# Gated linear attention layer on 8 cores: the head norm's scale moved from the scan to the output projection

## The chip, the cores and the metric

The kernel runs on all 8 cores of one Trainium2 chip. Each core computes one of the 8 sequences (4096 positions, width 1024) alone; nothing is exchanged. The metric is the device time of the slowest core in microseconds.

## What is computed

One layer in two parts, each followed by a layer norm of the residual sum. The first is gated linear attention with 4 heads (key width 256, value width 512), the second a gated feed-forward part with a shift by one position. The change touches the first:

```python
q = heads(x @ Wq, DK) * scale
k = heads(x @ Wk, DK)
v = heads(x @ Wv, DV)
gk = heads(log_sigmoid(x @ gk_w1 @ gk_w2 + gk_b2) / 16, DK)
o = _gla_scan(q, k, v, gk)          # S = S*exp(g_t) + k_t v_t ; o_t = q_t S
g = (x @ Wg).reshape(B, L, 4, 512)
rms = o * rsqrt(mean(o * o, axis=-1) + EPS)
o = rms * g_norm_w * (g * sigmoid(g))
x = layernorm(x + o.reshape(B, L, 2048) @ Wo)
```

The factor `rsqrt(mean(o * o) + EPS)` is one number for each position and head.

## The kernel before

Three phases run one after the other, each over 16 tiles of 256 positions. A1 makes the projections and the scan and writes the scaled scan output to memory (`orms`, bf16). A2 computes the gate, multiplies, projects with Wo, adds the residual, norms and writes `ybuf`. B is the feed-forward part. The weights of a phase lie in one large buffer (`arena`) that is loaded anew for each phase, by the SP queue behind the last write of the phase before.

Every engine works through its own list in the order in which the Python code emits groups (`S.group`, lines 59 to 83). A group names the buffers it reads and writes; from these the scheduler derives waits on one semaphore per engine. VectorE and ScalarE also wait for their own earlier groups. So a group that waits holds back all that is emitted behind it on its engine.

A1, one tile (`emit_a1_tile`): the gate matmuls (L294, L301) and ScalarE's Exp (L306), V (L315, copied out at L322), Q (L348), K (L364), transposes (L388), and then the heads. For head h TensorE computes the masked scores (L438), the state update (L453) and the output (L471 and L478) into `PO[h % 2]`, 128 partitions of value columns by 4 x 256 positions. VectorE masks the scores (L444 to L447), updates the state (L460) and casts it for two heads later (L485). ScalarE squares the output into `SQ1` (L489). The sum over the value columns lies across partitions, so it is made by matmuls with a column of ones. That is `scan_tail(h)`, emitted one head later: row sums into one row of 256 (L408), Ln and Exp on ScalarE for the power of -1/2 (L413, L417), a matmul that spreads the row over 128 partitions (L420), a copy out of PSUM (L423), and the multiplication that writes the output buffer `ot` (L425). The tails of heads 2 and 3 stand in a row at the end of the tile, before the next tile's L294.

A2, one tile (`emit_a2_tile`): 16 blocks of gate columns in four quarters of 32 matmuls (L543). Each quarter goes through ScalarE's Silu into half of `F1` (L550), through VectorE's scaling (L554) and, by two quarters, into the product with `ot` (L562). Then the output projection: 64 matmuls (L574), 32 for each half tb of the positions, into `PO[tb]`, in two groups by halves of the contraction. L583 adds the residual x and sums, L588 squares and sums, `emit_ln_tail` makes mean and reciprocal deviation in 17 small VectorE operations (L602 to L629) and writes Y (L634) from `F1`. The next tile's first two gate quarters need only PSUM and run beside this; its Silu (L550) writes `F1` and must wait for L634, and the third quarter needs the PSUM banks that this Silu reads.

## Time and profile before

| | us |
|---|---|
| median of 3 runs | 2378.61 |
| fastest, slowest run | 2376.2, 2538.15 |
| profiled execution, its time | 2377.61 |
| profiled execution, span of the slowest core | 2376.1 |
| TensorE busy, share of the span | 1776.1, 75% |
| VectorE | 1220.4, 51% |
| ScalarE | 464.9, 20% |
| mean granted TensorE clock of that core | 0.879 |

The table's busy times are of core 5, the slowest; the eight spans lie between 2359.6 and 2376.1 us. Time outside the span is 1.5 us. A clock of 1.00 is 2.4 GHz, one of 0.50 is 1.2 GHz.

### The profile page before, as it was taken

Reading aid. Unit: us, or ns where it says so; the run is one execution under the profiler, and the core shown is the slowest. Engines: PE = TensorE matmul, PEld = TensorE weight load, DVE = VectorE, ACT = ScalarE, POOL = GpSimd, SP = SyncE. Lnnn points to the kernel's source line nnn. Section 1 sums busy time; section 2 is a strip of 40 time slices with the busy share of each in tenths; the row PEclk is TensorE's granted clock in tenths of the full one; section 3 lists DMA queues with packets and bytes.
Section 4 is the critical chain, followed back from the end, with each engine's and each line's share of the span. In section 5 each row is a group of like instructions: output and inputs, shape, how many; then the busy total and the mean of one; then the engine's idle time right before and its main releaser. Section 6 shows DMA issues by size and latency. Waiting matters only on the chain.

```text
span 2376.1 us, 30525 instructions; the slowest of 8 cores (2359.6 to 2376.1 us)
## 1 busy us (share of the span) xinstructions
PE 1776.1 (75%) x11264; PEld 1095.4 (46%) x11264; DVE 1220.4 (51%) x2739; ACT 464.9 (20%) x627; POOL 48.5 (2%) x65
## 2 busy tenths in 40 slices
PE   0487887777887877877756888888986578777775
PEld 0245544445544445544434555555553244444442
DVE  0145544454544445544432454454445387777786
ACT  0122222222222222222210110111111122222110
POOL 0000000000000000000000000000000000000000
PEclk9978888888888778988867999999998798999998
DMA  6883222011010110110026433433431311111110
GB/s 100 105 118 62 53 39 48 21 27 26 11 27 21 25 28 15 22 28 18 19 53 204 125 105 83 125 116 88 107 116 57 120 71 72 71 71 72 71 69 38
DMA packets 128836, 157.29 MB, mean 66 GB/s; under 512 B 4321, under 2 KB 102626, under 8 KB 128242
## 3 DMA queue, kind: packets, MB, share of 16 engines
q0 software_dynamic: 42784, 56.76, 14.4%
q1 hardware_dynamic: 85906, 98.59, 12.3%
q8 instruction: 91, 1.49, 0.2%
q14 instruction: 55, 0.45, 0.1%
HBM read 144.98 MB, written 65.01 MB: 88 GB/s over the span
## 4 chain that ended last, share of the span: by engine, by line
PE 52%; DVE 25%; issue 9%; ACT 7%; DMA 6%; DVEq 1%; ACTq 0%; SPq 0%; POOLq 0%
PE PO L574 7%; PE PBIG L315 6%; PE PBIG L543 6%; PE PBIG L348 5%; PE PBIG L725 5%; PE PO L364 5%; PE PO L713 3%; PE PO L471 3%; DVE F L330 3%; PE PBIG L453 2%; PE PO L478 2%; PE PBIG L420 2%; DVE B L731 2%; DVE V L322 1%; DVE F L750 1%
## 5 line engine op out<-in xcount | busy, mean ns | idle before, releaser
L543 PE MATMUL PBIG<-B,arena 128*128 128x256 bf16 x2048 | 258.5, 293 | 105.1 <-ACT F L550 66.4
L543 PEld LDWEIGHTS PBIG<-B,arena 128*128 128x128 bf16 x2048 | 213.8, 105 | 151.0 <-issue 109.5
L574 PE MATMUL PO<-arena,O 128*128 128x512 bf16 x1024 | 226.2, 379 | 8.8 <-DVE O L562 8.8
L322 DVE CAST V<-PBIG 128x512 bf16<-128x512 f32 x128 | 86.6, 687 | 177.2 <-PE PBIG L315 173.9
L574 PEld LDWEIGHTS PO<-arena,O 128*128 128x128 bf16 x1024 | 99.0, 98 | 129.9 <-issue 16.2
L550 ACT ACTIVATE F<-PBIG 128x1024 f32<-128x1024 f32 x64 | 65.5, 1024 | 468.2 <-DVE Y L634 352.8
L554 DVE TENSOR_SCALAR V<-F,gnw_s 128x256 bf16<-128x256 f32 x256 | 73.7, 351 | 151.3 <-ACT F L550 151.2
L471 PE MATMUL PO<-B 128*128 128x256 bf16 x512 | 118.9, 321 | 39.4 <-DVE PM L447 39.1
L315 PE MATMUL PBIG<-arena,B 128*128 128x512 bf16 x512 | 131.2, 425 | 10.8 <-ACT F L306 10.8
L315 PE MATMUL PBIG<-arena,B1u 128*128 128x512 bf16 x512 | 131.0, 424 | 9.8 <-ACT F L306 9.8
L423 DVE COPY bcs<-PBIG 128x256 f32<-128x256 f32 x64 | 27.2, 425 | 188.5 <-PE PBIG L420 188.5
L489 ACT ACTIVATE SQ<-PO 128x1024 bf16<-128x1024 f32 x64 | 65.5, 1024 | 293.4 <-PE PO L478 293.4
L420 PE MATMUL PBIG<-rows,onesr_s 1*128 1x256 f32 x128 | 51.9, 491 | 88.1 <-ACT rows L417 88.1
L583 DVE SCALAR_TENSOR_TENSOR F<-PO,X 128x1024 f32<-128x1024 f32 x32 | 39.2, 1225 | 132.3 <-PE PO L574 132.3
L713 PE MATMUL PO<-arena,B 128*128 128x512 bf16 x256 | 62.1, 401 | 59.1 <-DMA arena<-wktbf 35.7
L460 DVE SCALAR_TENSOR_TENSOR Ss<-Ss,eac,PBIG 128x512 f32<-128x512 f32 x128 | 95.2, 744 | 12.8 <-PE PBIG L453 5.8
L478 PE MATMUL PO<-PM,V 128*128 128x128 bf16 x768 | 99.8, 247 | 0.0
L354 DVE TENSOR_TENSOR B<-PBIG,F 128x2048 bf16<-128x2048 f32 x16 | 36.7, 2292 | 119.5 <-PE PBIG L348 119.5
L315 PEld LDWEIGHTS PBIG<-arena,B 128*128 128x128 bf16 x512 | 54.4, 107 | 87.5 <-issue 40.0
L315 PEld LDWEIGHTS PBIG<-arena,B1u 128*128 128x128 bf16 x512 | 54.3, 107 | 86.4 <-issue 38.9
L453 PE MATMUL PBIG<-V,B 128*128 128x512 bf16 x256 | 85.9, 470 | 0.2 <-ACT B L393 0.2
L719 ACT ACTIVATE F<-PO 128x1024 f32<-128x1024 f32 x32 | 32.8, 1024 | 264.8 <-DVE F L760 257.8
(119 smaller groups left out, 2669.8 us busy)
## 6 DMA issues: line engine op xcount, KB each, us to landing
orms<-O SPq DMA_DIRECT2D x16, 1024.0 KB
X<-x SPq DMA_DIRECT2D x16, 1024.0 KB
O<-orms SPq DMA_DIRECT2D x16, 1024.0 KB
ybuf<-Y SPq DMA_DIRECT2D x16, 1024.0 KB
Y<-ybuf POOLq DMA_DIRECT2D x16, 1024.0 KB, 5.2
out<-X SPq DMA_DIRECT2D x16, 1024.0 KB
B<-xt POOLq DMA_DIRECT2D x24, 512.0 KB, 7.0
arena<-wv POOLq DMA_DIRECT2D x1, 4096.0 KB, 28.4
```

The source lines that it names most:

```text
L315: fns = [lambda E, kc=kc, tb=tb, grp=grp, bank=bank, xfm=xfm: E.matmul(PBIG[:, bank * 512:(bank + 1) * 512], xfm[:, kc * 256 + tb * 128:kc ...
L322: S.group("vector", [lambda E, o=oap, b=bank: E.tensor_copy(o, PBIG[:, b * 512:(b + 1) * 512])], reads=[bPB[bank]], writes=[bV1q[tb * 2 + ...
L348: fns.append(lambda E, m=m, kc=kc, xfm=xfm: E.matmul(PBIG[:, m * 256:(m + 1) * 256], arena[:, A1_WQ + kc * 1024 + m * 128:A1_WQ + kc * 102 ...
L364: fns.append(lambda E, m=m, mm=mm, kc=kc, p=po, xfm=xfm: E.matmul(p[:, mm * 256:(mm + 1) * 256], arena[:, A1_WK + kc * 1024 + m * 128:A1_W ...
L420: S.group("tensor", [lambda E: E.matmul(PBIG[:, 1536:1792], onesr[:, :], rows[0:1, 256:512], start=True, stop=True)], reads=[bROWS, bCONST ...
L453: fns = [lambda E, sb=sb, h=h, kc2=kc2, bank=bank: E.matmul(PBIG[:, bank * 512:(bank + 1) * 512], B5t[:, sb * 1024 + (2 * h + kc2) * 128:s ...
L471: fns.append(lambda E, h=h, m4=m4, kc2=kc2, p=po, sl=slot: E.matmul(p[:, m4 * 256:(m4 + 1) * 256], B6t[:, sl + kc2 * 512 + m4 * 128:sl + k ...
L478: E.matmul(p[:, m4 * 256 + tb * 128:m4 * 256 + tb * 128 + 128], V1t[:, sb * 2048 + h * 512 + m4 * 128:sb * 2048 + h * 512 + m4 * 128 + 128 ...
L543: fns.append(lambda E, m=m, mm=mm, kc=kc, b0=b0, xfm=xfm: E.matmul(PBIG[:, b0 * 512 + mm * 256:b0 * 512 + (mm + 1) * 256], arena[:, A2_WG ...
L574: fns.append(lambda E, tb=tb, ng=ng, kc=kc, p=po: E.matmul(p[:, ng * 512:(ng + 1) * 512], ot[:, kc * 256 + tb * 128:kc * 256 + tb * 128 + ...
L713: fns.append(lambda E, tb=tb, ng=ng, kc=kc, p=po, x=xrt: E.matmul(p[:, ng * 512:(ng + 1) * 512], x[:, kc * 256 + tb * 128:kc * 256 + tb * ...
L725: fns.append(lambda E, m=m, kc=kc, x=xkt: E.matmul(PBIG[:, m * 256:(m + 1) * 256], arena[:, B_WK + kc * 1024 + m * 128:B_WK + kc * 1024 + ...
```

## The change

The scale of a head's output is no longer applied in A1. ScalarE copies the unscaled output into `ot` right behind the square. `scan_tail` copies the row of sums out of PSUM on VectorE and turns it, by two matmuls of one column each, into a column per 128 positions; the 8 columns of a tile are copied into `rowsA`. Before A2 one sequence of VectorE operations (`emit_rstdA`, with Newton steps) turns all of `rowsA` into scales. In A2 the output projection is made in 8 groups of 8 matmuls, one for each half tb and head, that take turns in the two PO buffers; VectorE reads each with its scale and sums them in `F1`. The residual add reads `F1` in place of PSUM and is emitted, for both halves, behind all groups.

```diff
             def scan_tail(h):
...
-                S.group("scalar", [lambda E: E.activation(
-                    rows[0:1, 0:256], PBIG[0:1, 1792:2048], AF.Ln,
-                    scale=np.float32(1.0 / 512.0), bias=EPS)],
+                S.group("vector", [lambda E: E.tensor_copy(
+                    rows[0:1, 0:256], PBIG[0:1, 1792:2048])],
                     reads=[bPB[3]], writes=[bROWS])
-                S.group("scalar", [lambda E: E.activation(
-                    rows[0:1, 256:512], rows[0:1, 0:256], AF.Exp,
-                    scale=np.float32(-0.5))], writes=[bROWS])
-                S.group("tensor", [lambda E: E.matmul(
-                    PBIG[:, 1536:1792], onesr[:, :], rows[0:1, 256:512],
-                    start=True, stop=True)], reads=[bROWS, bCONST], writes=[bPB[3]])
-                S.group("vector", [lambda E: E.tensor_copy(bcs[:, :], PBIG[:, 1536:1792])],
-                        reads=[bPB[3]], writes=[bBCS])
-                S.group("vector", [lambda E, h=h, p=po: E.tensor_tensor(
-                    ot[:, h * 1024:(h + 1) * 1024].rearrange("p (m t) -> p m t", m=4),
-                    p[:, :].rearrange("p (m t) -> p m t", m=4),
-                    bcs[:, :].unsqueeze(1).broadcast_to([128, 4, 256]),
-                    ALU.mult)], reads=[pob, bBCS], writes=[ob])
+                fns = [lambda E, tc=tc, h=h: E.matmul(
+                    PBIG[:, 1536 + h * 2 + tc:1536 + h * 2 + tc + 1],
+                    rows[0:1, tc * 128:(tc + 1) * 128], onesr[0:1, 0:1],
+                    start=True, stop=True) for tc in range(2)]
+                S.group("tensor", fns, reads=[bROWS, bCONST], writes=[bPB[3]])
...
                     reads=[pob], writes=[bSQs[h % 2]])
+                S.group("scalar", [lambda E, h=h, p=po: E.copy(
+                    ot[:, h * 1024:(h + 1) * 1024], p[:, :])],
+                    reads=[pob], writes=[ob])
                 if h > 0:
                     scan_tail(h - 1)
             scan_tail(3)
+            S.group("vector", [lambda E, i=i: E.tensor_copy(
+                rowsA[:, i * 8:(i + 1) * 8], PBIG[:, 1536:1544])],
+                reads=[bPB[3]], writes=[bRA])
...
+        def emit_rstdA():
+            xcol, fbc, ya_, tt_, yb_ = (F1t[:, 0:128], F1t[:, 128:256],
+                                        F1t[:, 256:384], F1t[:, 384:512],
+                                        F1t[:, 512:640])
+            for fn in [
+                lambda E: E.tensor_scalar(xcol, rowsA[:, :], float(1.0 / 512.0),
+                                          float(EPS), ALU.mult, ALU.add),
+                lambda E: E.tensor_copy(fbc, xcol.bitcast(I32)),
+                lambda E: E.tensor_scalar(tt_, fbc, -0.5, MAGICF, ALU.mult, ALU.add),
+                lambda E: E.tensor_copy(ya_.bitcast(I32), tt_),
+            ]:
+                S.group("vector", [fn], reads=[bRA], writes=[bF1])
+            cur, nxt = ya_, yb_
+            for it in range(3):
+                for fn in [
+                    lambda E, c=cur: E.tensor_tensor(tt_, c, c, ALU.mult),
+                    lambda E: E.tensor_tensor(tt_, tt_, xcol, ALU.mult),
+                    lambda E: E.tensor_scalar(tt_, tt_, -0.5, 1.5, ALU.mult, ALU.add),
+                    lambda E, c=cur, n=nxt: E.tensor_tensor(n, c, tt_, ALU.mult),
+                ]:
+                    S.group("vector", [fn], writes=[bF1])
+                cur, nxt = nxt, cur
+            S.group("vector", [lambda E, c=cur: E.tensor_copy(rstdA[:, :], c)],
+                    reads=[bF1], writes=[bRS])
...
             for tb in range(2):
-                po, pob = POt[tb], bPO[tb]
-                for kh in range(2):
+                for h in range(4):
+                    j = tb * 4 + h
+                    po, pob = POt[j % 2], bPO[j % 2]
...
-                                start=(kc == 0), stop=(kc == 15)))
-                    S.group("tensor", fns, reads=[bARH, obh[kh]], writes=[pob])
+                                start=(kk == 0), stop=(kk == 3)))
+                    S.group("tensor", fns, reads=[bARH, obh[h // 2]], writes=[pob])
+                    rc = rstdA[:, i * 8 + h * 2 + tb:i * 8 + h * 2 + tb + 1]
+                    if h == 0:
+                        S.group("vector", [lambda E, tb=tb, p=po, rc=rc: E.tensor_scalar(
+                            F1t[:, tb * 1024:(tb + 1) * 1024], p[:, :], rc, None,
+                            ALU.mult)], reads=[pob, bRS], writes=[bF1])
+                    else:
+                        S.group("vector", [lambda E, tb=tb, p=po, rc=rc:
+                                           E.scalar_tensor_tensor(
+                            F1t[:, tb * 1024:(tb + 1) * 1024], p[:, :], rc,
+                            F1t[:, tb * 1024:(tb + 1) * 1024], ALU.mult, ALU.add)],
+                            reads=[pob, bRS], writes=[bF1])
             a2_obh[i % 2] = obh
             for tb in range(2):
-                po, pob = POt[tb], bPO[tb]
-                S.group("vector", [lambda E, tb=tb, p=po, x=xt: E.scalar_tensor_tensor(
-                    F1t[:, tb * 1024:(tb + 1) * 1024], p[:, :], 1.0,
+                S.group("vector", [lambda E, tb=tb, x=xt: E.scalar_tensor_tensor(
+                    F1t[:, tb * 1024:(tb + 1) * 1024],
+                    F1t[:, tb * 1024:(tb + 1) * 1024], 1.0,
                     x[:, tb * 1024:(tb + 1) * 1024], ALU.mult, ALU.add,
                     accum_out=statr[:, tb:tb + 1])],
-                    reads=[pob, xb], writes=[bF1, bSTAT])
+                    reads=[xb], writes=[bF1, bSTAT])
```

On VectorE, in A1, from the tail of head 0 to the next tile's first operation, there stands before (PM are the masked scores, Ss the state, bcs the spread scale, O the output buffer `ot`):

```order
L423 COPY bcs<-PBIG 128x256
L425 TENSOR_TENSOR O<-PO,bcs 128x1024
L444 TENSOR_TENSOR PM<-PBIG,maskut_s 128x128
L446 CAST PM<-PBIG 128x128
L447 TENSOR_TENSOR PM<-PBIG,maskut_s 128x128
L460 SCALAR_TENSOR_TENSOR Ss<-Ss,eac,PBIG 128x512 x2
L423 COPY bcs<-PBIG 128x256
L425 TENSOR_TENSOR O<-PO,bcs 128x1024
L423 COPY bcs<-PBIG 128x256
L425 TENSOR_TENSOR O<-PO,bcs 128x1024
L299 CAST z1b<-PO 16x256
```

And now, from the tail of head 1 (line numbers are the changed kernel's; rows is the row of sums):

```order
L417 COPY rows<-PBIG 1x256
L439 TENSOR_TENSOR PM<-PBIG,maskut_s 128x128
L441 CAST PM<-PBIG 128x128
L442 TENSOR_TENSOR PM<-PBIG,maskut_s 128x128
L455 SCALAR_TENSOR_TENSOR Ss<-Ss,eac,PBIG 128x512 x2
L417 COPY rows<-PBIG 1x256 x2
L493 COPY rowsA<-PBIG 128x8
L304 CAST z1b<-PO 16x256
```

The multiplication of 128x1024 no longer stands ahead of the next head's masks, and the copy ahead of them is of one row.

On VectorE, in A2, from the product with the gate to the first operations of the layer norm, before (V is the gate, X the residual, statr the sums):

```order
L554 TENSOR_SCALAR V<-F,gnw_s 128x256 x8
L562 TENSOR_TENSOR O<-O,V 128x2048
L583 SCALAR_TENSOR_TENSOR F,statr<-PO,X 128x1024
L588 SCALAR_TENSOR_TENSOR F,statr<-F 128x1024
L583 SCALAR_TENSOR_TENSOR F,statr<-PO,X 128x1024
L588 SCALAR_TENSOR_TENSOR F,statr<-F 128x1024
L602 TENSOR_SCALAR statr<-statr 128x2
```

And now:

```order
L580 TENSOR_SCALAR V<-F,gnw_s 128x256 x8
L588 TENSOR_TENSOR O<-O,V 128x2048
L609 TENSOR_SCALAR F<-PO,rstdA 128x1024
L614 SCALAR_TENSOR_TENSOR F<-PO,rstdA,F 128x1024 x3
L609 TENSOR_SCALAR F<-PO,rstdA 128x1024
L614 SCALAR_TENSOR_TENSOR F<-PO,rstdA,F 128x1024 x3
L620 SCALAR_TENSOR_TENSOR F,statr<-F,X 128x1024
L626 SCALAR_TENSOR_TENSOR F,statr<-F 128x1024
L620 SCALAR_TENSOR_TENSOR F,statr<-F,X 128x1024
L626 SCALAR_TENSOR_TENSOR F,statr<-F 128x1024
L640 TENSOR_SCALAR statr<-statr 128x2
```

Eight reads of PSUM are new, and both residual adds and both squares stand behind the last of them.

## Rows read from the trace of the kernel before

**Rows 1.** Busy time of each engine in two stretches: PE, PEld, DVE, ACT, POOL, clock, DMA
```profile
161.63:1228.68 1067.05, 841.77 (x5519) 522.32 (x5519) 513.97 (x900) 276.54 (x420) 14.33 (x17) 0.85 0.15 30
1268.53:1835.00 566.47, 480.85 (x3088) 313.78 (x3088) 273.33 (x795) 70.96 (x70) 12.93 (x15) 0.93 0.38 107
```

**Rows 2.** Who waited for whom: us in total, times, longest us
```profile
ACT F L550 <- DVE Y L634: 352.8, 15, 24.1
...
PE PBIG L420 <- ACT rows L417: 88.1, 64, 1.5
...
PE PBIG L543 <- ACT F L550: 66.4, 15, 4.7
```

**Rows 3.** Timeline of an A1 tile's heads: start, us, engine, instruction, [idle before]
```profile
636.84 0.60 PE L408 MATMUL PBIG<-SQ,onesb_s 128*1 128x256 bf16 x4
637.01 1.02 ACT L489 ACTIVATE SQ<-PO 128x1024 bf16<-128x1024 f32 x1 [2.22 <-PE PO L478]
637.02 0.69 DVE L485 CAST B<-Ss 128x1024 bf16<-128x1024 f32 x1 [0.45 <-PE PO L478]
...
638.91 0.29 PEld L420 LDWEIGHTS PBIG<-rows,onesr_s 1*128 1x128 f32 x2 [1.76 <-issue]
638.94 0.81 PE L420 MATMUL PBIG<-rows,onesr_s 1*128 1x256 f32 x2 [1.50 <-ACT rows L417]
...
640.29 1.91 PE L453 MATMUL PBIG<-V,B 128*128 128x512 bf16 x4
...
642.41 0.53 PE L471 MATMUL PO<-B 128*128 128x256 bf16 x2 [0.21 <-DVE PM L447]
...
644.19 0.60 PE L408 MATMUL PBIG<-SQ,onesb_s 128*1 128x256 bf16 x4
...
647.23 1.03 PE L453 MATMUL PBIG<-V,B 128*128 128x512 bf16 x4
...
649.55 0.58 PE L471 MATMUL PO<-B 128*128 128x256 bf16 x2 [1.29 <-DVE PM L447]
...
652.62 0.76 PE L408 MATMUL PBIG<-SQ,onesb_s 128*1 128x256 bf16 x4
...
655.49 0.42 DVE L423 COPY bcs<-PBIG 128x256 f32<-128x256 f32 x1 [4.58 <-PE PBIG L420]
...
656.06 0.72 PE L408 MATMUL PBIG<-SQ,onesb_s 128*1 128x256 bf16 x4 [0.68 <-DVE bcs L423]
...
657.96 1.19 PE L420 MATMUL PBIG<-rows,onesr_s 1*128 1x256 f32 x2 [1.18 <-ACT rows L417]
659.07 1.88 PE L294 MATMUL PO<-B,arena 128*16 128x256 bf16 x8
```

**Rows 4.** Timeline of A2: its first gate matmuls, and a later tile's end
```profile
1268.53 16.89 PE L543 MATMUL PBIG<-B,arena 128*128 128x256 bf16 x128 [38.66 <-DMA arena<-wgbf]
...
1322.62 1.23 DVE L562 TENSOR_TENSOR O<-O,V 128x2048 bf16<-128x2048 bf16 x1
...
1323.99 10.52 PE L574 MATMUL PO<-arena,O 128*128 128x512 bf16 x48 [0.50 <-DVE O L562]
...
1334.34 7.15 PE L543 MATMUL PBIG<-B,arena 128*128 128x256 bf16 x64
1334.68 1.22 DVE L583 SCALAR_TENSOR_TENSOR F<-PO,X 128x1024 f32<-128x1024 f32 x1 [4.41 <-PE PO L574]
...
1336.02 1.23 DVE L588 SCALAR_TENSOR_TENSOR F<-F 128x1024 f32<-128x1024 f32 x1
...
1343.38 1.53 DVE L634 TENSOR_SCALAR Y<-F,statr 128x1024 f32<-128x1024 f32 x2
...
1346.18 8.66 PE L543 MATMUL PBIG<-B,arena 128*128 128x256 bf16 x64 [4.68 <-ACT F L550]
```

**Rows 5.** Busy time in two short stretches (columns as in Rows 1)
```profile
639.50:642.50 3.00, 2.79 (x12) 1.19 (x12) 2.48 (x6) 0.00 (x0) 0.00 (x0) 0.50 0.00 0
1890.50:1897.00 6.50, 3.34 (x16) 1.50 (x16) 6.17 (x12) 0.00 (x0) 0.00 (x0) 1.00 0.00 0
```

More of the change, by code:

```diff
@@ L156, in build_program @@
         statr = sb("statr", [128, 32], F32)
+        rowsA = sb("rowsA", [128, 128], F32)
+        rstdA = sb("rstdA", [128, 128], F32)
         pcol0 = sb("pcol0", [128, 8], BF16)
@@ L206, in build_program @@
         bSTAT = Buf("statr")
+        bRA = Buf("rowsA")
+        bRS = Buf("rstdA")
         bPCOL = [Buf("pcol0"), Buf("pcol1")]
@@ L249, in build_program @@
         S.group("vector", [lambda E: E.memset(Ss[:, :], 0.0)], writes=[bS])
+        S.group("vector", [lambda E: E.memset(rowsA[:, :], 1.0)], writes=[bRA])
         S.group("vector", [lambda E: E.memset(pcol0[:, :], 0.0)], writes=[bPCOL[0]])
@@ L406, in scan_tail @@
             def scan_tail(h):
-                po, pob = POt[h % 2], bPO[h % 2]
                 fns = [lambda E, m4=m4, sl=(h % 2) * 1024: E.matmul(
@@ L567, in emit_a2_tile @@
             for tb in range(2):
-                po, pob = POt[tb], bPO[tb]
-                for kh in range(2):
+                for h in range(4):
+                    j = tb * 4 + h
+                    po, pob = POt[j % 2], bPO[j % 2]
                     fns = []
                     for ng in range(2):
-                        for kk in range(8):
-                            kc = kh * 8 + kk
-                            fns.append(lambda E, tb=tb, ng=ng, kc=kc, p=po: E.matmul(
+                        for kk in range(4):
+                            kc = 4 * h + kk
+                            fns.append(lambda E, tb=tb, ng=ng, kc=kc, kk=kk, p=po: E.matmul(
                                 p[:, ng * 512:(ng + 1) * 512],
@@ L782, in build_program @@
             load_phase_a2_weights()
+            emit_rstdA()
             for i in range(NT):
```

## The prediction

> **What bounds the kernel now.** I read the busy shares by phase first, then the longest waits, then one tile of each changed phase in order of time. The busy time by phase [rows 1] is given for the two phases that the change touches: A1 (projections and scan, seen from its second tile on) and A2 (gate and output projection). TensorE is busy 842 of 1067 us in A1 (79%) and 481 of 566 in A2 (85%), VectorE only 48% in both. So TensorE's stream sets the time, and what counts is where it stands still. The waits [rows 2] name two such places in the code touched: 88.1 us in 64 waits in A1, where the broadcast matmul of L420 waits for ScalarE's Exp of L417, and 66.4 us in 15 waits in A2, where the third quarter of the gate matmuls waits for the Silu of L550, itself held 352.8 us in total by the last write of the layer norm (L634), which must finish with F1 first.
>
> One tile of A1 [rows 3] shows the whole tail. Behind head 1 the row sums start at 636.84, the broadcast (L420) only at 638.94. Then VectorE does L423 and L425, and the mask operations L444 to L447 of the next head queue behind them; the next head's scan output (L471) starts at 642.41. Behind head 2 the row sums start at 644.19, the broadcast again 2.10 later, and L471 at 649.55; here the four L453 matmuls were over at 648.26 (647.23 + 1.03), so TensorE stood for 1.29 us. At the end of the tile two tails stand in a row, from 652.62 to the next tile's L294 at 659.07 (the second row sums at 656.06, its broadcast at 657.96). One tile of A2 [rows 4] shows that the second output projection group waits 0.50 for L562, that L583 starts at 1334.68 behind the last one, that VectorE then works to the end of L634 at 1344.91, and that TensorE does 64 gate matmuls meanwhile and then stands 4.68 us, to 1346.18.
>
> **A1, what goes and what comes.** Per head two small ScalarE operations, the 128-wide broadcast, L423 and L425 go. In come a ScalarE copy of 128x1024, a VectorE copy of a 1x256 row, and two matmuls of one column each.
> - ScalarE copy: priced as the square, 1.02 [rows 3]. Nothing waits for it: its output buffer is used again two heads later, some 7 us on, and ScalarE was busy 277 of 1067 us [rows 1]. Cost 0. Were that cover gone, it would be 1.02 x 4 x 16 = 65 us.
> - Row copy: 0.42, the price of L423 (a 128x256 copy out of PSUM). A release of VectorE by TensorE costs about 0.17 (the last output projection ends 0.17 ahead of L583 at 1334.68, as 1323.99 + 10.52 = 1334.51 [rows 4]), the way back 0.14 (L423's end 655.92 to L408 at 656.06). So the pause behind the row sums is 0.17 + 0.42 + 0.14 = 0.73 in place of 1.50.
> - The one-column matmuls: the trace has none. The two weight loads of one fp32 matmul take 0.29 [rows 3], so four take about 0.6, near the 0.81 of the one broadcast that goes. I take them as equal to it. Bounds: 0.5 and 1.4 (loads half hidden; two broadcasts of 0.7), or from 0.3 us less to 0.6 us more per head.
>
> Sum per tile at an unchanged clock. Head 2: 2.10 from row sums to broadcast becomes 1.43 (0.60, then VectorE is in the cast of L485 until 637.71, then 0.42 + 0.14), which saves 0.67, and 0.2 of waiting for the mask goes: 0.9. Head 3: 2.10 becomes 1.33, saves 0.77, and the 1.29 behind L425 goes: 2.1. End of tile: the two pauses save 0.6 and 0.5, the 0.68 in which L408 waits for L423 goes, and the last broadcast at the low clock (1.11 to L294) becomes about 0.7: 2.1. Together 5.1 us, over 16 tiles 82 us.
>
> The clock adds to this. The granted clock is 0.50 of full speed (1.2 GHz) behind 639.5 [rows 5], after a head with long pauses, and L471 to L408 from 649.55 reads as the same again. There the four L453 matmuls take 1.91 instead of 1.03 and a head's 20 output matmuls 3.07 to the row sums (649.55 to 652.62) instead of 1.78 (642.41 to 644.19). If both stretches went, a tile would gain another 2.5. The heads get denser (from row sums to row sums 7.35 and 8.43 us now, with 1.7 and 2.8 of pause; then about 5.3 with 0.8), but row sums and one-column matmuls are thin work, so I take 1.5. A1 saves 6.6 per tile, **106 us**; bounds: 5.1 - 2.4 = 2.7 per tile (43 us) and 5.1 + 2.5 + 1.2 = 8.8 (141 us).
>
> **A2, what comes.** The scale by head can't stay in the sum over 16 blocks, so the 64 output matmuls are cut into 8 groups of 8, each read from PSUM by VectorE with its scale and added in F1; the residual is added after that, from SBUF. Per tile 8 reads of PSUM are new, 128 in all and some 157 us of VectorE time (L583 itself stays, with an SBUF source). What counts is where they stand.
> - Price of one: L583 takes 1.23 from PSUM and L588 1.23 from SBUF alone [rows 4], so the source doesn't matter; 1.23, and 0.10 to the next one. Lower bound 0.81 for the plain scaling (L634: 1.54 for two), upper 1.7 (four times L423's 0.42 for 256 columns [rows 3]).
> - Group turn: with two PO buffers, group j+2 waits for the read of group j: 0.17 + 1.23 + 0.14 = 1.54. TensorE's own group takes 8 x 0.219 = 1.75 (48 in 10.52). So it stays hidden, by 0.2 us. At the upper bound it is 2.0, which costs 0.25 in six turns and 0.5 at the end, 2.0 per tile.
> - Start: the read of the first group queues on VectorE behind L562 (over at 1322.62 + 1.23 = 1323.85), so the third group starts at 1323.85 + 0.10 + 1.23 + 0.14 = 1325.32 instead of 1323.99: +1.33.
> - End: before, L583 and L588 of the first half lay beside the second half's matmuls. Now every residual add comes after the last group: one PSUM read (1.33), the first half's add and square (1.34 each, as 1334.68 to 1336.02) stand ahead of what was there: +4.0, all of it ahead of L634, hence of the Silu and of the third gate quarter. TensorE has no other work: its two ready quarters are over in 7.15.
> - Sum 5.3 per tile. The last tile pays too, since B's weights are loaded only behind its write of ybuf.
> - Clock: today's pause of 4.68 ends in a low stretch: 64 gate matmuls take 8.66 instead of 7.15, 1.5 lost; after the pause of 38.66 at the start of A2 128 of them take 16.89 instead of twice 7.15, 2.6 lost [rows 4]. A pause of 8.6 (4.68 + 4.0) lies between: +0.6.
>
> 5.9 per tile, **94 us**; bounds 4.9 (78 us, the plain scaling at 0.81) and 9.9 (158 us): 5.3, 1.1 for the full price of the long pause, 2.0 for reads at 1.7, 1.5 for a second low stretch inside the output projection.
>
> Other edits cost nothing: some 18 VectorE operations on 128x128 for all scales at once, about 5 us, beside the 38.66 in which TensorE waits for the A2 weights; 16 copies of 128x8; a memset during the first loads. If that cover were gone, 5 us. B is not touched.
>
> The Trainium skill ("TensorE: Matmul & The Clock Gate", section "A second HAM failure mode: psum-queue depth-cycling") says that a kernel that cycles through PSUM banks can idle briefly between its groups so often that the clock swings between its levels. That speaks against the new groups of A2. By my turn of 1.54 against 1.75 there are no such gaps but the one of 1.83; by the rule the third rival below would be the case.
>
> **Sum.** 2377.6 (the profiled execution; span 2376.1) - 106 + 94 = 2365.6, that is 2366; the median of the runs shown, 2378.6, is 1 us above the profiled one and I leave that out.
>
> **Rivals.**
> 1. The scan's clock recovers fully (2.5 instead of 1.5) and the one-column matmuls cost 0.15 less each tail: 5.1 + 2.5 + 0.6 = 8.2 per tile, 131 us, against A2 at 5.3, 85 us: 2332. For it: in B, from 1890.5 to 1897, with a TensorE pause of over 3 us in it (busy 3.34 of 6.5), the clock stays at 1.00 [rows 5]. Against: in the scan it falls after pauses of 1.5 us between thin matmuls.
> 2. The end of the A2 tile is hidden (only the 1.33 counts, 21 us): 2377.6 - 106 + 21 = 2293. Against it stands the 352.8 us for which the Silu waits for L634; it would need TensorE work that isn't there.
> 3. Slower: A2's longer pauses pull the clock down in the output projection. The pause behind the second group grows from 0.50 to 1.83; if a stretch at 1.2 GHz follows that costs 1.5 like today's, and the long pause costs its full 2.6 (+1.1), A2 pays 5.3 + 1.5 + 1.1 = 7.9, 126 us, while A1's clock stays as it is, 82 us: 2422. It decides from the point where A2 pays more per tile than A1 saves. For it: the pauses of 1.5 us in the scan, with 0.50 behind them. Against: the pause of B in rows 5, longer than 1.83, with full matmuls on both sides as here.
> 4. The change does not do what it says: the two new steps of A1 (row copy, one-column matmuls) cost as much as the old ones, and only L425 leaves VectorE: 43 us saved, 94 paid: 2429.
>
> **Chances.** Forecast 0.58, rival 1 0.20, rival 2 0.02, rival 3 0.14, rival 4 0.06. The range reaches from a little below rival 1 to short of rival 3: 2325 to 2412. Below 2331 lies 2% faster, about what a measurement of this kernel can tell: half of rival 1 and rival 2, 0.12; above 2425 part of rivals 3 and 4, 0.07; between them 0.81.
>
> **What would show it.** Right: an A1 tile of 64 to 65 us instead of 71 (1067.05 over 15 tiles [rows 1]), the wait behind L408 at 0.7, no wait of L471 for the mask in heads 2 and 3; in A2 a tile of 41 instead of the mean of 35.4 (566.47 over 16), a TensorE pause of 8 to 9 us ahead of the third quarter, PO groups 1.75 apart. Wrong: an A1 tile above 68 or below 63; groups of A2 further apart than 1.8; a granted clock of 0.50 between 1325 and the end of the groups; any change of B's tile.

## The result and the profile after

The changed kernel takes 2318.1 us against 2378.3 us before, a ratio of 0.9747 (95% interval 0.9735 to 0.9758): 60 us less, where 12 less were forecast. The forecast time and range (2366, 2325 to 2412) missed it on the fast side; the direction was right, the size was a fifth of the real one. The profiled execution's slowest core has a span of 2315.7 us. Some executions of every kernel here are slower by some per cent, with the cores of one die or of both at a lower granted clock; the ratios and the times of the experiments leave them out.

The same two stretches as in [rows 1], now on core 2 (columns as there):

```profile
150.96:1073.00 922.04, 773.05 (x5641) 507.01 (x5640) 444.61 (x858) 288.69 (x360) 14.01 (x17) 0.92 0.21 36
1110.11:1773.00 662.89, 492.26 (x3088) 313.34 (x3088) 436.18 (x923) 70.96 (x70) 12.97 (x15) 0.87 0.33 91
```

A1 went from 1067 to 922 us and its mean granted clock from 0.85 to 0.92; A2 went from 566 to 663 us and its clock from 0.93 to 0.87. TensorE's busy time fell in A1 by 69 us (842 to 773) though it makes more matmuls (5641 for 5519): some 15 of the 69 are the matmuls of L420, which are shorter now (51.9 us in the whole kernel before, 36.6 now), and the rest is the same work done faster: the clock has a large part. To separate the tiles, I took the first and last start of one operation that each tile has once (timeline of VectorE: the cast of z1b in A1, the first write of Y in A2):

```profile
89.81 0.41 DVE L304 CAST z1b<-PO 16x256 bf16<-16x256 f32 x1 [49.56 <-PE PO L299]
...
1011.85 0.41 DVE L304 CAST z1b<-PO 16x256 bf16<-16x256 f32 x1 [0.81 <-PE PO L299]
...
1155.13 1.53 DVE L672 TENSOR_SCALAR Y<-F,statr 128x1024 f32<-128x1024 f32 x2
...
1769.77 1.54 DVE L672 TENSOR_SCALAR Y<-F,statr 128x1024 f32<-128x1024 f32 x2 [0.30 <-DVE statr L667]
```

| mean tile, from 15 intervals | before | after | forecast |
|---|---|---|---|
| A1 | 71.2 | 61.5 | 64.6 |
| A2 | 34.9 | 41.0 | 40.8 |
| B | 30.8 | 30.8 | 30.8 |

Sixteen tiles of -9.7 and +6.1 give -58 us, which is all but 2 us of the result. A2 came out as worked out, B did not move; the error is in A1.

The waits that answer to [rows 2] (who waited for whom: us in total, times, longest):

```profile
ACT F L576 <- DVE Y L672: 437.3, 15, 31.0
...
PE PBIG L569 <- ACT F L576: 127.7, 15, 8.8
...
PE PBIG L420 <- DVE rows L417: 44.8, 64, 0.7
```

The pause behind the row sums is 0.70 (44.8 over 64), forecast 0.73. The one ahead of the third gate quarter doubled to 8.5 (127.7 over 15), forecast 8.6.

One tile of A1 that answers to [rows 3] (timeline):

```profile
628.32 0.60 PE L412 MATMUL PBIG<-SQ,onesb_s 128*1 128x256 bf16 x4
...
629.11 0.41 DVE L417 COPY rows<-PBIG 1x256 f32<-1x256 f32 x1
...
629.66 0.57 PE L420 MATMUL PBIG<-onesr_s,rows 1*128 1x1 f32 x4 [0.74 <-DVE rows L417]
...
630.51 1.03 PE L448 MATMUL PBIG<-V,B 128*128 128x512 bf16 x4
...
631.73 0.38 PE L466 MATMUL PO<-B 128*128 128x256 bf16 x2 [0.19 <-DVE PM L442]
...
633.36 0.60 PE L412 MATMUL PBIG<-SQ,onesb_s 128*1 128x256 bf16 x4
...
638.32 0.60 PE L412 MATMUL PBIG<-SQ,onesb_s 128*1 128x256 bf16 x4
...
641.92 1.04 PE L299 MATMUL PO<-B1u,arena 128*16 128x256 bf16 x8
```

From row sums to row sums it is now 5.04 and 4.96 us; in the tile shown of before it was 7.35 and 8.43. The state matmuls (L448) take 1.03 in every head behind the first. Even the next tile's first eight matmuls (L299) take 1.04 where they took 1.88: TensorE is still at 2.4 GHz there.

One tile of A2 that answers to [rows 4]:

```profile
1335.06 1.28 DVE L609 TENSOR_SCALAR F<-PO,rstdA 128x1024 f32<-128x1024 f32 x1
1336.45 1.28 DVE L614 SCALAR_TENSOR_TENSOR F<-PO,rstdA,F 128x1024 f32<-128x1024 f32 x1
1336.48 10.61 PE L601 MATMUL PO<-arena,O 128*128 128x512 bf16 x48 [1.70 <-DVE F L609]
...
1347.27 1.28 DVE L614 SCALAR_TENSOR_TENSOR F<-PO,rstdA,F 128x1024 f32<-128x1024 f32 x1 [0.44 <-PE PO L601]
1348.67 1.23 DVE L620 SCALAR_TENSOR_TENSOR F<-F,X 128x1024 f32<-128x1024 f32 x1
...
1350.01 1.23 DVE L626 SCALAR_TENSOR_TENSOR F<-F 128x1024 f32<-128x1024 f32 x1
...
1361.33 1.02 ACT L576 ACTIVATE F<-PBIG 128x1024 f32<-128x1024 f32 x1 [28.77 <-DVE Y L672]
```

The third group waits 1.70 for the first read, the 48 matmuls behind it take 10.61 without a stop (10.52 before), so the turns of the two PO buffers are hidden; the last read, both adds and both squares stand one behind the other ahead of the Silu. Not every tile is like this one: in two of the 16 the third group waits 2.04 and the 48 matmuls take 12.29, at a granted clock of 0.86:

```profile
1418.87 12.29 PE L601 MATMUL PO<-arena,O 128*128 128x512 bf16 x48 [2.04 <-DVE F L609]
```

### The profile page after: what moved, and what is told of

It reads as the page before. It is cut to its first block, busy times and chain, and to the rows that moved or that the text cites. A ratio compares the mean times of both kernels' runs of the same rounds, so it can differ in the third digit from the quotient of the medians.

```text
span 2315.7 us, 31040 instructions; the slowest of 8 cores (2309.2 to 2315.7 us)
## 1 busy us (share of the span) xinstructions
PE 1711.8 (74%) x11392; PEld 1077.3 (47%) x11392; DVE 1313.2 (57%) x2837; ACT 477.8 (21%) x563; POOL 48.2 (2%) x65
## 4 chain that ended last, share of the span: by engine, by line
PE 55%; DVE 27%; issue 7%; DMA 6%; ACT 3%; DVEq 1%; ACTq 0%; SPq 0%; POOLq 0%
PE PO L601 10%; PE PBIG L569 7%; PE PBIG L320 7%; PE PBIG L353 5%; PE PBIG L763 5%; PE PO L369 5%; PE PO L751 4%; PE PO L466 3%; DVE F L335 3%; PE PBIG L448 2%; PE PO L473 2%; DVE F L620 2%; DVE F L626 2%; DVE B L769 2%; PE PBIG L420 2%
## 5 line engine op out<-in xcount | busy, mean ns | idle before, releaser
L569 PE MATMUL PBIG<-B,arena 128*128 128x256 bf16 x2048 | 264.8, 297 | 165.7 <-ACT F L576 127.7
L601 PE MATMUL PO<-arena,O 128*128 128x512 bf16 x1024 | 231.2, 383 | 28.1 <-DVE F L609 27.6
L614 DVE SCALAR_TENSOR_TENSOR F<-PO,rstdA,F 128x1024 f32<-128x1024 f32 x96 | 123.3, 1284 | 47.6 <-PE PO L601 45.5
L466 PE MATMUL PO<-B 128*128 128x256 bf16 x512 | 101.2, 280 | 12.1 <-DVE PM L442 12.1
L398 ACT CAST B<-PBIG 128x512 bf16<-128x512 f32 x64 | 37.5, 586 | 241.0 <-PE PBIG L393 238.2
L473 PE MATMUL PO<-PM,V 128*128 128x128 bf16 x768 | 86.3, 222 | 0.0
L751 PE MATMUL PO<-arena,B4u 128*128 128x512 bf16 x256 | 60.8, 394 | 25.9 <-DVE F L788 25.9
L448 PE MATMUL PBIG<-V,B 128*128 128x512 bf16 x256 | 78.9, 438 | 0.0
```

Of the source, the lines that this page charges most:

```text
L448: fns = [lambda E, sb=sb, h=h, kc2=kc2, bank=bank: E.matmul(PBIG[:, bank * 512:(bank + 1) * 512], B5t[:, sb * 1024 + (2 * h + kc2) * 128:s ...
L466: fns.append(lambda E, h=h, m4=m4, kc2=kc2, p=po, sl=slot: E.matmul(p[:, m4 * 256:(m4 + 1) * 256], B6t[:, sl + kc2 * 512 + m4 * 128:sl + k ...
L473: E.matmul(p[:, m4 * 256 + tb * 128:m4 * 256 + tb * 128 + 128], V1t[:, sb * 2048 + h * 512 + m4 * 128:sb * 2048 + h * 512 + m4 * 128 + 128 ...
L569: fns.append(lambda E, m=m, mm=mm, kc=kc, b0=b0, xfm=xfm: E.matmul(PBIG[:, b0 * 512 + mm * 256:b0 * 512 + (mm + 1) * 256], arena[:, A2_WG ...
L601: fns.append(lambda E, tb=tb, ng=ng, kc=kc, kk=kk, p=po: E.matmul(p[:, ng * 512:(ng + 1) * 512], ot[:, kc * 256 + tb * 128:kc * 256 + tb * ...
L614: E.scalar_tensor_tensor(F1t[:, tb * 1024:(tb + 1) * 1024], p[:, :], rc, F1t[:, tb * 1024:(tb + 1) * 1024], ALU.mult, ALU.add)],
```

## Where A1's time went, by stretches of a tile

I cut each of 14 inner tiles of A1 at four places of TensorE's timeline (first gate matmul, first V matmul, first K matmul, first row sums) and took means:

| us per tile | gate to V | V to K | K to row sums | row sums to next tile | all |
|---|---|---|---|---|---|
| before | 5.61 | 25.03 | 18.72 | 21.63 | 70.99 |
| after | 4.28 | 24.88 | 18.64 | 13.60 | 61.41 |

All but 0.2 of the 9.6 lies in the last stretch (the tails) and in the gate stretch behind it. In the kernel before, the tails of different tiles differ with the clock. Busy time in the tails of three of its tiles, and in the gate stretch behind the last of them (columns as in Rows 1):

```profile
353.63:373.82 20.19, 11.19 (x86) 6.44 (x85) 9.63 (x17) 5.87 (x11) 0.00 (x0) 0.98 0.40 86
422.23:444.27 22.04, 13.22 (x87) 7.66 (x85) 9.63 (x17) 5.87 (x11) 0.00 (x0) 0.86 0.00 1
636.84:659.07 22.23, 14.54 (x86) 8.07 (x84) 9.63 (x17) 5.87 (x11) 0.00 (x0) 0.79 0.00 1
659.07:664.66 5.59, 3.74 (x17) 1.94 (x17) 2.04 (x3) 0.89 (x3) 0.00 (x0) 0.50 0.38 117
```

And of the changed kernel:

```profile
628.32:641.92 13.60, 10.42 (x95) 7.29 (x93) 6.43 (x15) 5.78 (x6) 0.00 (x0) 1.00 0.01 4
641.92:646.10 4.18, 2.33 (x18) 1.39 (x18) 0.58 (x2) 0.90 (x3) 0.00 (x0) 0.78 0.75 239
```

With hardly any low stretch the tails of before take 20.19; at 0.79 they take 22.23. So of the 8.0 us in the tails 20.2 - 13.6 = 6.6 are work and waits at 2.4 GHz and 21.6 - 20.2 = 1.4 are the clock, and the 1.3 of the gate stretch are the clock again. In the changed kernel the tails of all 14 tiles have a clock of 1.00 and take 13.59 to 13.78. The waits of that full-clock tile of before are the ones to compare with the changed kernel's (timeline, TensorE alone):

```profile
353.63 0.60 PE L408 MATMUL PBIG<-SQ,onesb_s 128*1 128x256 bf16 x4
...
359.06 0.38 PE L471 MATMUL PO<-B 128*128 128x256 bf16 x2 [1.36 <-DVE PM L447]
...
360.69 0.60 PE L408 MATMUL PBIG<-SQ,onesb_s 128*1 128x256 bf16 x4
```

In the whole tail of this tile the four pauses behind the row sums make 5.7 us, in the changed kernel's tile 2.8; the waits for the masks make 2.7 and 0.4; the 0.68 for L423 is gone. So of the 6.6 about 2.9 are the shorter way from the row sums to the next matmul and 3.0 are waits behind VectorE. This is a reading of two traces. The experiments ask whether it holds.

## Experiments

Times are medians, or follow from the ratio to the kernel before, which is given with its 95% interval.

**Do the two halves add up?** The first kernel has the new A1 and the output projection of before:

```diff
-                for h in range(4):
-                    j = tb * 4 + h
-                    po, pob = POt[j % 2], bPO[j % 2]
+                for kh in range(2):
...
-            emit_rstdA()
```

> The new A1 (unscaled copy, sums turned into columns) with the output projection of before; the scale by head is left out, so only the time is of use. If the two halves of the change add up: an A1 tile of 61.5 us, an A2 tile of 34.9 us, 2318 - 16 x 6.1 = 2220 us. If they interact (for instance the clock that A1 leaves behind), it is off by more than 10 us.

Measured: ratio 0.9346 (0.9324 to 0.9369), 2225 us; tiles of 61.5, 35.0 and 30.6.

The second has the old A1 and the new projection:

```diff
+        S.group("vector", [lambda E: E.memset(rstdA[:, :], 1.0)], writes=[bRS])
...
+                for h in range(4):
+                    j = tb * 4 + h
```

> The A1 of before with the new output projection in 8 groups, its scales set to 1 (the scale is already in the data). If the halves add up: an A1 tile of 71.2, an A2 tile of 41.0, 2378 + 98 = 2476 us. If they interact, off by more than 10 us.

Measured: 1.0386 (1.0366 to 1.0406), 2472 us; tiles of 71.2, 40.9 and 31.0. Both times are within 5 us of what adding up gives: A1's half is worth -155, A2's +92, together -63 where the change has -60. What follows can be asked of each half by itself.

**Is it the clock?** First in the kernel before: matmuls that nobody needs, in the pause ahead of the broadcast.

```diff
                 S.group("tensor", fns, reads=[bSQs[h % 2], bCONST], writes=[bPB[3]])
+                S.q["tensor"].extend([lambda E: E.matmul(
+                    PBIG[:, 384:512], ident[:, :], ident[:, :],
+                    start=True, stop=True)] * 12)
```

> The kernel before, with 12 matmuls of 128x128 into unused PSUM columns put between row sums and broadcast, where TensorE stands for 1.5 us. They take 0.7 us at 2.4 GHz, 1.3 at 1.2 GHz, so they fit into the pause and no operation that counts moves. Clock theory (the part of A1's gain that I missed is TensorE staying at 2.4 GHz when the heads are denser): the low stretches in heads 2 and 3 go, an A1 tile loses 2.5 to 3.5 us, 2322 to 2338 us in all. Work theory (what I missed is work and waiting that went, the clock has little part): 2378 us within 6, or a little slower.

Measured: 0.9945 (0.9921 to 0.9969), 2367 us; tails of 21.42 in the mean. Neither number was met: 12 us were gained, not 40 to 56 and not none. Two tiles, by the same view:

```profile
491.38:513.65 22.27, 16.94 (x135) 10.89 (x133) 9.62 (x17) 5.87 (x11) 0.00 (x0) 0.85 0.00 1
634.29:654.39 20.10, 14.20 (x135) 9.11 (x133) 9.63 (x17) 5.87 (x11) 0.00 (x0) 0.99 0.00 1
```

The filling did not move any other work: at a clock of 0.99 the tails take 20.10, as before (20.19). But only 5 of the 14 inner tiles stay up (3 of 14 before), and the gate stretch is at 0.50 in all. The 12 matmuls fill about half of a pause (0.84 us of them, then TensorE still waits 0.72), and the 1.3 us waits of heads 2 and 3 for the masks are not filled at all. My expectation took the best case for the clock and left the other pauses out. This run is inconclusive on the size.

So the question was turned round: make the pauses of the changed kernel long, and fill them.

```diff
+                for _ in range(3):
-                S.group("vector", [lambda E: E.tensor_copy(
-                    rows[0:1, 0:256], PBIG[0:1, 1792:2048])],
-                    reads=[bPB[3]], writes=[bROWS])
+                    S.group("vector", [lambda E: E.tensor_copy(
+                        rows[0:1, 0:256], PBIG[0:1, 1792:2048])],
+                        reads=[bPB[3]], writes=[bROWS])
```

> The changed kernel with the row copy of each tail made three times, one after the other, so that TensorE's pause there grows from 0.7 to about 1.75 us. Work theory: 4 x 1.04 = 4.2 us per tile, 2318 + 66 = 2384 us. Clock theory: the low stretches come back on top of this, up to 3.5 us per tile: 2390 to 2440 us, with the four state matmuls at 1.9 instead of 1.03 us in some heads.

Measured: 1.0185 (1.0167 to 1.0203), 2424 us; an A1 tile of 68.3. The tails take 19.0 or 20.0, turn and turn about, 19.61 in the mean, and the gate stretch 5.59.

The same kernel with the pause filled:

```diff
+                S.q["tensor"].extend([lambda E: E.matmul(
+                    PBIG[:, 384:512], ident[:, :], ident[:, :],
+                    start=True, stop=True)] * 20)
                 for _ in range(3):
```

> The kernel with the row copy made three times (2424 us) plus 20 matmuls of 128x128 into unused PSUM columns in the pause of 1.7 us that this makes; nothing else moves. Clock theory: TensorE keeps 2.4 GHz through the heads and the next tile's gate matmuls, 1.9 + 1.3 us per tile less, 2372 to 2390 us. Work theory: 2424 us within 6.

Measured: 0.9946 (0.9928 to 0.9963), 2367 us, 57 us less than without the 1280 useless matmuls. Tails of both, unfilled:

```profile
479.38:499.45 20.07, 12.96 (x94) 8.91 (x92) 9.82 (x23) 5.78 (x6) 0.00 (x0) 0.81 0.16 47
547.82:566.84 19.02, 11.90 (x95) 8.22 (x93) 9.82 (x23) 5.78 (x6) 0.00 (x0) 0.91 0.12 32
```

and filled:

```profile
461.30:479.02 17.72, 15.21 (x173) 11.77 (x173) 9.72 (x23) 5.78 (x6) 0.00 (x0) 1.00 0.13 34
```

17.72 is what the pauses alone should cost, 13.60 + 4 x 1.03. The rest of the unfilled kernel's 19.61, 1.9 us, and its gate stretch (5.59 against 4.35) were the clock, and TensorE's activity alone takes them away. The stretch from V to K behind them came down as well, by 0.8 (24.65 to 23.88 on the cores profiled), which I had not expected; with it the time fell 5 us below my range. For the changed kernel with longer pauses this shows the mechanism: pauses in the heads bring the granted clock down to 0.50 for stretches that then slow work outside the pauses too. That the kernel before loses its time in the same way is read from its tiles, and the run with its pauses partly filled does not show how much.

With two copies, between the changed kernel and three:

```diff
+                for _ in range(2):
```

> The changed kernel with the row copy made twice: the pause behind the row sums grows from 0.7 to about 1.2 us, between the changed kernel (2318) and three copies (2424). Work theory: 4 x 0.52 = 2.1 us per tile, 2352 us. Clock theory: the clock holds until a pause is long enough, so either 2352 (it still holds) or up to 2.8 us per tile more (2397); with three copies it took 3.0 of 7.0 us per tile. A straight line between the two neighbours would be 2371.

Measured: 0.9957 (0.9934 to 0.998), 2370 us, on the straight line. It is not a middle state of each tile, though. Two tiles of core 5:

```profile
390.36:408.17 17.81, 12.39 (x95) 8.62 (x93) 8.08 (x19) 5.78 (x6) 0.00 (x0) 0.86 0.09 27
520.37:536.02 15.65, 10.41 (x94) 7.29 (x92) 8.08 (x19) 5.78 (x6) 0.00 (x0) 1.00 0.08 23
```

Twelve of the 14 tiles took 15.65 to 15.87 at 0.98 to 1.00 (13.60 + 4 x 0.52 = 15.68), the other two 17.45 and 17.81 with low stretches. With pauses near 1.2 us most tails keep their clock here and some lose it. The gate stretch behind the tails is less forgiving: it takes 5.42 in the mean and never under 5.15, although most tails before it ran at 1.00. So of the 3.4 us that a tile of core 5 is longer (64.8 for 61.4), 2.1 are the pauses, 1.1 the gate stretch and 0.3 the low tails.

**What is the fixed part?** I had laid the 1.3 us waits of heads 2 and 3 to the masks queueing behind the multiplication. In the kernel before, the masks were put first:

```diff
+            def scan_apply(h):
+                po, pob = POt[h % 2], bPO[h % 2]
                 S.group("vector", [lambda E: E.tensor_copy(bcs[:, :], PBIG[:, 1536:1792])],
                         reads=[bPB[3]], writes=[bBCS])
...
                 S.group("vector", fns, reads=[bPB[0], bCONST], writes=[bPMm])
+                if h > 1:
+                    scan_apply(h - 2)
...
+            scan_apply(2)
             scan_tail(3)
+            scan_apply(3)
```

> The kernel before, with the copy of the spread scale and the multiplication by it emitted behind the next head's masks instead of ahead of them. If the 1.3 us wait of heads 2 and 3 is only that the masks queue behind the multiplication (as I put it): it goes, 2.6 us per tile, 2336 us. Rival: the output matmuls also need the PO buffer which that multiplication reads, so the same wait stands under another name: 2378 us within 6.

Measured: 1.0124 (1.0085 to 1.0163), 2410 us: neither number. It is slower than both, and the wait has changed its name (timeline of one head):

```profile
656.84 0.29 DVE L447 TENSOR_TENSOR PM<-PBIG,maskut_s 128x128 bf16<-128x128 f32 x1 [2.43 <-PE PBIG L441]
...
657.44 0.41 DVE L426 COPY bcs<-PBIG 128x256 f32<-128x256 f32 x1
658.03 1.22 DVE L428 TENSOR_TENSOR O<-PO,bcs 128x1024 bf16<-128x1024 f32 x1 [0.17 <-DVE bcs L426]
659.40 0.58 PE L476 MATMUL PO<-B 128*128 128x256 bf16 x2 [1.80 <-DVE O L428]
```

The output matmuls write the PO buffer that the multiplication reads. With the multiplication last, that buffer comes free last, 1.80 us are lost where it was 1.29, and the clock of the tails falls to 0.63 to 0.76. In the kernel before, two waits lay one under the other, and the trace names only the later.

Is it then ScalarE's taking over of 128x1024 that helps? In the changed kernel the copy goes back to VectorE:

```diff
-                S.group("scalar", [lambda E, h=h, p=po: E.copy(
-                    ot[:, h * 1024:(h + 1) * 1024], p[:, :])],
-                    reads=[pob], writes=[ob])
...
                 S.group("tensor", fns, reads=[bROWS, bCONST], writes=[bPB[3]])
+                S.group("vector", [lambda E, h=h, p=po: E.tensor_copy(
+                    ot[:, h * 1024:(h + 1) * 1024], p[:, :])],
+                    reads=[pob], writes=[ob])
```

> The changed kernel with the copy of a head's output to the output buffer made by VectorE, behind the one-column matmuls, where the multiplication stood; ScalarE's copy goes. What it tells: the share of A1's gain that comes from taking 128x1024 off VectorE and releasing PO early. By my sum the two waits of 1.3 us come back, 2.6 us per tile, 42 us: 2360 us at an unchanged clock; with the low stretches back, up to 2.8 per tile more, 2405 us. If the shorter chain to the scale were all of the gain: 2318 us within 6.

Measured: 0.9739 (0.9694 to 0.9784), 2320 us: no difference that this interval of about 10 us to either side can show. The number that I had called the rival was right. The reason stands in the timeline:

```profile
631.20 0.41 DVE L417 COPY rows<-PBIG 1x256 f32<-1x256 f32 x1
631.54 1.20 DVE L426 CAST O<-PO 128x1024 bf16<-128x1024 f32 x1
631.75 0.57 PE L420 MATMUL PBIG<-onesr_s,rows 1*128 1x1 f32 x4 [0.74 <-DVE rows L417]
...
632.87 0.29 DVE L443 TENSOR_TENSOR PM<-PBIG,maskut_s 128x128 bf16<-128x128 f32 x1
```

The copy does not need the scale, so it starts ahead of the one-column matmuls and is over when the masks' input comes. One edit tests this: let it wait for them (against the kernel just shown). It does one thing more: the copy now counts as a reader of the PSUM bank bPB[3], so the next row sums, which write there, have to wait for it.

```diff
                 S.group("vector", [lambda E, h=h, p=po: E.tensor_copy(
                     ot[:, h * 1024:(h + 1) * 1024], p[:, :])],
-                    reads=[pob], writes=[ob])
+                    reads=[pob, bPB[3]], writes=[ob])
```

> The kernel with the copy on VectorE (2320 us), where the copy now also waits for the one-column matmuls, as the multiplication had to wait for the spread scale. Dependency theory (what the change took out of A1 is that the release of the PO buffer hangs on the scale, not VectorE's work): the copy starts 0.9 us later, the masks behind it too, 1.7 us per tile in heads 2 and 3, 27 us, and up to 2.8 per tile more where the clock falls: 2345 to 2392 us. Rival (the length of the chain to the scale is all that counts): 2320 us within 6.

Measured: 0.9988 (0.9976 to 1.0), 2377 us, 57 us more for a wait on 0.57 us of matmuls. The new waits, in the same view:

```profile
661.59 0.57 PE L420 MATMUL PBIG<-onesr_s,rows 1*128 1x1 f32 x4 [0.74 <-DVE rows L417]
...
662.33 1.23 DVE L426 CAST O<-PO 128x1024 bf16<-128x1024 f32 x1 [0.89 <-PE PBIG L420]
...
664.29 0.38 PE L470 MATMUL PO<-B 128*128 128x256 bf16 x2 [0.83 <-DVE PM L446]
...
674.77 0.60 PE L412 MATMUL PBIG<-SQ,onesb_s 128*1 128x256 bf16 x4 [1.48 <-DVE O L426]
```

Tails of 16.75 instead of 13.50 at a clock of 0.96 or more, so mostly fixed cost, and a gate stretch back at 5.59 (4.49 without the wait). Heads 2 and 3 are 0.7 longer each: the masks queue behind the copy, which waits for the column. The end of the tile is 1.5 longer, and that is the edit's second effect: the row sums of head 3 wait 1.48 for the copy of head 2, where the kernel before made them wait 0.68 for L423 and not for the multiplication. I had priced the fixed part at 1.7 and had missed the end. So the run shows that a hold on PO until the scale is there costs 1.4 us per tile in the heads, and the clock behind it; its 57 us are more than that hold alone.

**Is ScalarE's copy covered?** It is made twice:

```diff
+                S.group("scalar", [lambda E, h=h, p=po: E.copy(
+                    ot[:, h * 1024:(h + 1) * 1024], p[:, :])],
+                    reads=[pob], writes=[ob])
```

> The changed kernel with ScalarE's copy of each head's output made twice. Cover theory (ScalarE's copy lies beside TensorE's work, the head's cycle is 5.0 us, ScalarE then has 3.1 of it): 2318 us within 4, except where the second copy delays the square of the last head, up to 1 us per tile, 16 us. If the copy stood on the path: 1.0 x 4 x 16 = 65 us more, 2383 us.

Measured: 0.974 (0.9722 to 0.9758), 2318 us. It is covered, with 1 us per head to spare; the tails lengthen from 13.60 to 13.87.

**What does A2 pay for, and can it be had for less?** The residual is added by the first head's read, the sum is made by the last one's:

```diff
-                    if h == 0:
-                        S.group("vector", [lambda E, tb=tb, p=po, rc=rc: E.tensor_scalar(
+                    base = xt if h == 0 else F1t
+                    kw = dict(accum_out=statr[:, tb:tb + 1]) if h == 3 else {}
+                    S.group("vector", [lambda E, tb=tb, p=po, rc=rc, b=base, kw=kw:
+                                       E.scalar_tensor_tensor(
+                        F1t[:, tb * 1024:(tb + 1) * 1024], p[:, :], rc,
+                        b[:, tb * 1024:(tb + 1) * 1024], ALU.mult, ALU.add, **kw)],
...
-            for tb in range(2):
-                S.group("vector", [lambda E, tb=tb, x=xt: E.scalar_tensor_tensor(
```

> The changed kernel, A2 alone edited: the first head's read adds the residual in place of the plain scaling, the last head's read makes the sum, and the square of a half follows its own last read. If the 4.0 us at the end of the tile are what A2 pays (my sum): they go, some 0.8 comes back where the first square stands between two reads, an A2 tile of 37.4 to 37.8 instead of 41.0, 2260 to 2268 us. If A2 pays for the turns between its 8 groups instead: 2318 us within 10.

Measured: 0.9508 (0.9487 to 0.9528), 2263 us, an A2 tile of 37.6. The 4.0 us at the end of the tile are most of what A2 paid: 3.4 of its 6.1 are gone, and one first square between two reads takes 0.85 as a wait of TensorE.

The squares on ScalarE, with F1 as one buffer:

```diff
-                S.group("vector", [lambda E, tb=tb: E.scalar_tensor_tensor(
+                S.group("scalar", [lambda E, tb=tb: E.activation(
                     F2t[:, tb * 1024:(tb + 1) * 1024],
-                    F1t[:, tb * 1024:(tb + 1) * 1024], 1.0,
-                    F1t[:, tb * 1024:(tb + 1) * 1024], ALU.mult, ALU.mult,
+                    F1t[:, tb * 1024:(tb + 1) * 1024], AF.Square,
                     accum_out=statr[:, 2 + tb:3 + tb])],
```

> As the kernel with the residual folded in, but both squares with their sums are made by ScalarE, idle there. If the end of the tile sets A2: the first square no longer delays a read (-0.8 us), the last one is 1.02 + 0.3 for the change of engine in place of 1.34 (0), an A2 tile of 36.6 to 37.0, 2246 to 2256 us. Rival: ScalarE has to load another function table for the square and again for the Silu, at 1.28 us each on the path: an A2 tile of 38 to 39.5, 2270 to 2295 us.

Measured: 0.9516 (0.9497 to 0.9534), 2264 us, an A2 tile of 37.5. Nothing gained, and not for the reason of the rival either: no table is loaded between the two functions (the trace has three table loads in all, one per phase, as before). VectorE's next read waits for the square of the other half, since both name F1:

```profile
1329.06 1.06 ACT L615 ACTIVATE F<-F 128x1024 f32<-128x1024 f32 x1 [9.09 <-DVE F L611]
1330.02 0.19 ACT L615 ACTIVATION_READ_ACCUMULATOR F<-F 128x1 f32 x1
1330.31 1.28 DVE L611 SCALAR_TENSOR_TENSOR F<-PO,rstdA,X 128x1024 f32<-128x1024 f32 x1 [1.35 <-ACT F L615]
...
1331.74 3.61 PE L601 MATMUL PO<-arena,O 128*128 128x512 bf16 x16 [0.74 <-DVE F L611]
```

With that wait taken off the reads (the square takes a ticket of its own, for which only the layer norm waits):

```diff
+                S.need("scalar", bF1.ready)
                 S.group("scalar", [lambda E, tb=tb: E.activation(
...
-                    reads=[bF1], writes=[bF2, bSTAT])
+                    writes=[bF2, bSQA])
+            S.need("vector", bSQA.ready)
             emit_ln_tail(i, bF1, F1t, bY[i % 2], Yt[i % 2])
```

> As the kernel with both squares on ScalarE, but VectorE's next read no longer waits for the square of the other half (their halves of F1 are told apart). The wait of 1.35 that VectorE had there goes and with it 0.74 of TensorE's wait: an A2 tile of 36.7 instead of 37.5, 2250 us. If the A2 tile is set by something else by now: 2263 us within 5.

Measured: 0.9462 (0.9421 to 0.9504), 2254 us, an A2 tile of 36.8. The read follows its own group again:

```profile
1323.03 1.06 ACT L617 ACTIVATE F<-F 128x1024 f32<-128x1024 f32 x1 [9.09 <-DVE F L612]
1323.41 1.28 DVE L612 SCALAR_TENSOR_TENSOR F<-PO,rstdA,X 128x1024 f32<-128x1024 f32 x1 [0.47 <-PE PO L602]
```

This kernel beats both, by 5.4% and 2.8%. What A2 still pays against before is the wait of the third group (1.70 instead of 0.50) and some clock.

## Why the prediction was wrong, and where it was right

Per A1 tile, by the prediction's own steps:

| step | predicted | measured |
|---|---|---|
| tails at an unchanged clock | 5.1 | 6.6 |
| clock in the tails | 1.5 | 1.4 |
| clock in the next tile's gate matmuls | none | 1.3 |
| the rest of the tile | none | 0.2 |

- **The sum at an unchanged clock was read off a tile with a low clock.** "Head 2 ... 0.2 of waiting for the mask goes: 0.9" is the step that failed. In the tile shown TensorE did the state matmuls of head 2 at 1.2 GHz, in 1.91, and so reached the output matmuls late; VectorE's chain does not know that clock, and the wait shrank to 0.21. In the tile from 353.63, at 2.4 GHz, the same wait is 1.36. Head 2 saves 7.06 - 5.04 = 2.0 at that clock. The low clock had covered 1.15 us of wait, and my sum at an unchanged clock left it out. The end of the tile was 0.4 too small as well: from the row sums of head 2 to the next tile it took 6.13 us at full clock and takes 3.60, 2.5 saved where I had 2.1.
- **The clock was counted only where the pauses are.** Its share in the tails came out right (1.4 for 1.5), but by luck: I took 1.5 of 2.5 at stake for a recovery in part, while the recovery was whole (1.00 in all 14 tails) and what was at stake was smaller, 22.23 - 20.19 = 2.0 in the tile shown and 1.4 in the mean. That the gate matmuls of the next tile, 5.6 us at 0.50 in every tile, would come up too was not in the sum. The three kernels with longer pauses show it as part of the same thing: 5.59 with the row copy made three times, 5.42 with two, 4.35 with three and the pauses filled, 4.28 in the changed kernel.
- **The row copy** (0.73 forecast, 0.70), **the one-column matmuls** (taken as equal; 0.57 a group, 0.50 to the next matmul, so 0.1 to 0.2 better than the broadcast) and **ScalarE's copy at nothing** held; the last was tested by doubling it.
- **Why the masks waited** was put incompletely. The waits went from 1.3 us to 0.2 each, but moving the masks alone would have left them: PO was the second cause, and both hung on the multiplication, which hung on the scale.
- **A2 was right in each term:** +1.20 at the start (1.33 forecast), +4.1 at the end (4.0: the pause went from 4.4 in the mean to 8.5), turns hidden (48 matmuls in 10.61), and 0.8 left for the clock (0.6). The PSUM read cost 1.28 instead of 1.23.
- **The rivals.** The first, full recovery of the clock, was the nearest (2332 for 2318), and its chance of 0.20 too small. The third happened in 2 of 16 tiles, where the third group waited 2.04 (12.29 for 48 matmuls, 1.7 lost each time); behind a pause of 1.70 the clock stayed up, and so its price of 1.5 for every tile was not paid. The Trainium skill's "TensorE: Matmul & The Clock Gate", section "A second HAM failure mode: psum-queue depth-cycling", did not apply to the turns of the projection, which leave no idle time (48 matmuls in 10.61). For the heads of A1 the row copy made three times and then filled showed what that section describes, idle time between bursts paid a second time in clock.
- **The range** was too narrow on the fast side. My bound of 141 us for A1 was passed (156), since the bound too was built on the wait of 0.21 and had no term for the gate stretch. An A1 tile below 63 us was named in the prediction as a sign of being wrong, and it is there (61.5).

It stays open how much of the 1.4 and 1.3 us a filled kernel of before would have won: filling half of each pause behind the row sums, and none of the waits for the masks, did not hold the clock.

## What to carry to other kernels

Read the terms of a sum from a stretch at the clock that the changed kernel will have: a wait beside a slow TensorE is shorter than the same wait beside a fast one, so savings in waiting and in clock are not to be added from one tile. When a value that is ready late (a norm's scale) only multiplies, apply it where it doesn't hold a buffer: the same 128x1024 cost nothing that could be measured on VectorE once it didn't wait for the scale, and 57 us when it did and held PO and a PSUM bank meanwhile. If a change splits an accumulation, fold the other operands into its first and last read, and look for pairs of waits that lie one under the other before moving one of them.

## What the runs showed of the hardware

- In this loop of about 5 us, TensorE pauses of 0.7 us kept a granted clock of 1.00; pauses near 1.2 us kept it at 0.98 or more in 12 of 14 tiles; pauses of 1.7 us brought it down in all 14 that were read (0.81 to 0.91 over the tails). Filled with matmuls of 128x128, the last kept 1.00 again and the kernel was 57 us faster for doing more. In the output projection of the changed kernel pauses of 1.70 and one of 1.98 were followed by a clock of 1.00, two of 2.04 by 0.86.
- VectorE's read of 128x1024 fp32 from PSUM with a scale per partition took 1.28 us, with a fixed scale 1.23 (L583 of before).
- ScalarE's square with a running sum took 1.06 us and 0.19 for the sum, and no table load stood between it and the Silu on either side.
- Two fp32 matmuls of one column took 0.57 us in four parts, about as long as their four weight loads (0.52), against 0.67 for one broadcast of 256 columns in two parts.
